# Selective scan layer: third token tile of each state scaled by ScalarE, summed on TensorE in bursts of four states

**Profile.** The page is one execution under the profiler, slowest core; times in us unless marked ns, Lnnn a source line. Parts: engine busy times, 40 slices in busy tenths (PEclk is TensorE's granted clock), DMA queues, the critical chain, the costliest instruction groups (busy, mean ns, idle before and its releaser), DMA issues.

```text
span 8947.2 us, 108351 instructions
## 1 busy us (share of the span) xinstructions
PE 7033.3 (79%) x32552; PEld 4394.3 (49%) x32552; DVE 7982.4 (89%) x9948; ACT 5727.5 (64%) x8532; POOL 6922.9 (77%) x6468
## 2 busy tenths in 40 slices
PE   5777778878778788787877778787787887788786
PEld 4444445545445445444544445454454554445444
DVE  5998998998998998989989989989989989899896
ACT  1666666666666666666666666666666666666664
POOL 1787877877877877778877878878778777787776
PEclk7899999999999999999999999999999999999998
DMA  5111111111111111111111111111111111111111
GB/s 177 40 39 48 43 41 46 46 41 46 43 41 46 41 46 46 38 46 48 39 46 43 41 48 44 41 46 43 41 48 42 42 46 38 46 48 38 46 41 31
DMA packets 415259, 415.10 MB, mean 46 GB/s; under 512 B 280642, under 2 KB 347587, under 8 KB 414676
## 3 DMA queue, kind: packets, MB, share of 16 engines
q1 hardware_dynamic: 414676, 408.16, 14.9%
HBM read 372.45 MB, written 35.65 MB: 46 GB/s over the span
## 4 chain that ended last, share of the span: by engine, by line
PE 36%; DVE 27%; issue 20%; ACT 13%; POOL 3%; DVEq 1%; DMA 1%; SPq 0%; POOLq 0%; ACTq 0%
DVE h L1047 12%; PE ps L498 10%; DVE y L1060 8%; PE ps L563 4%; PE ps L506 4%; ACT ps L748 3%; PE ps L482 3%; PE ps L550 3%; ACT hs L757 3%; PE ps L530 3%; POOL dbu L880 2%; PE ps L464 2%; DVE ps L1034 2%; DVE st L1092 2%; PE ps L454 2%
## 5 line engine op out<-in xcount | busy, mean ns | idle before, releaser
L880 POOL TENSOR_TENSOR dbu<-du,bb 128x512 f32<-128x512 f32 x4096 | 5164.4, 1275 | 1380.3 <-DVE h L1047 1370.9
L1047 DVE TENSOR_TENSOR_SCAN h<-ps,carry,dbu 128x512 f32<-128x512 f32 x3072 | 3863.7, 1272 | 377.0 <-ACT ps L748 367.0
L498 PE MATMUL ps<-cst,h 128*128 128x128 f32 x16384 | 2723.0, 293 | 1743.3 <-ACT hs L757 1071.1
L748 ACT ACTIVATE ps<-delta,a_neg 128x512 f32<-128x512 f32 x4096 | 2805.8, 688 | 1841.3 <-DVE h L1047 1834.5
L498 PEld LDWEIGHTS ps<-cst,h 128*128 128x128 f32 x16384 | 1985.6, 149 | 3515.6 <-ACT hs L757 1508.5
L1060 DVE SCALAR_TENSOR_TENSOR y<-ps,cs,y 128x512 f32<-128x512 f32 x2880 | 2103.0, 730 | 232.7 <-PE ps L498 223.9
L1047 DVE TENSOR_TENSOR_SCAN h<-ps,dbu 128x512 f32<-128x512 f32 x1024 | 1225.1, 1211 | 166.9 <-ACT ps L748 165.5
L454 PE MATMUL ps<-xn,w_in 128*128 128x512 f32 x2048 | 1151.6, 647 | 8.2 <-DVE v L1034 6.3
L506 PE MATMUL ps<-hs,cst 128*128 128x512 f32 x2048 | 1057.9, 598 | 0.0
L757 ACT ACTIVATE hs<-ps,cs 128x512 f32<-128x512 f32 x1024 | 688.2, 672 | 11.4 <-PE ps L498 11.4
L550 PE MATMUL ps<-h,w_f 128*128 128x512 f32 x1024 | 567.7, 639 | 0.9 <-ACT h L782 0.9
(11 more groups left out here) (102 smaller groups left out, 7421.1 us busy)
## 6 DMA issues: line engine op xcount, KB each, us to landing
bb<-b_rows SPq DMA_DIRECT2D x512, 512.0 KB, 3.7
xt<-in_x SPq DMA_DIRECT2D x64, 512.0 KB, 4.1
xw<-in_x SPq DMA_DIRECT2D x128, 256.0 KB, 5.2
out<-xt SPq DMA_DIRECT2D x128, 256.0 KB, 3.5
u<-in_x SPq DMA_DIRECT2D x8, 2048.0 KB, 9.2
sz<-in_x SPq DMA_DIRECT2D x8, 2048.0 KB, 9.7
b_rows<-xd SPq DMA_DIRECT2D x64, 32.0 KB, 3.8
w_in<-in_win_t SPq DMA_DIRECT2D x1, 1024.0 KB
```

The source lines that it names most:

```text
L498: mm = pe.transpose(turned_bank(n, q)[:, j * P:(j + 1) * P], state(c, n)[:, j, q * P:(q + 1) * P], ident)
L748: act.activation(decay_bank(s), delta[:, par(c), j, :], ACT.Exp, scale=a_neg[:, j, n:n + 1]).then_inc(da_set, 1)
L880: pool.tensor_tensor(dbu[:, n % 2, j, :], du[:, j, :], bb[:, g % 2, r, :], ALU.mult).then_inc(dbu_set, 1)
L1047: dve.tensor_tensor_scan(state(c, n)[:, j, :], decay_bank(s), dbu[:, n % 2, j, :], 0.0 if at_start(c) else carry[:, n, j:j + 1], ALU.mult, ...
```

**Starting point.**

- median of 3 executions: 8948.53 us (8942.66 to 8953.27)
- the profiled execution: time: 8948.96 us
- the profiled execution: span: 8947.2 us
- VectorE busy: 7982.4 us (89%)
- TensorE matmul busy: 7033.3 us (79%)
- TensorE weight load busy: 4394.3 us (49%)
- GpSimd busy: 6922.9 us (77%)
- ScalarE busy: 5727.5 us (64%)
- mean granted TensorE clock: 0.941

**Reference program.**

```python
def step(h, inp):
    d_t, B_t, C_t, u_t = inp
    dA = jnp.exp(d_t[..., None] * A)
    h = dA * h + (d_t * u_t)[..., None] * B_t[:, None, :]
    y = jnp.einsum('bdn,bn->bd', h, C_t)
    return (h, y)
...
y = ys.transpose(1, 0, 2) + xi * Dp
y = y * jax.nn.silu(z)
return y @ out_proj_w.T
...
h = h + mamba(h, ...)
h = layer_norm(h, norm1_g, norm1_b)
y = jax.nn.relu(h @ ffn1_w.T + ffn1_b)
y = y @ ffn2_w.T + ffn2_b
h = layer_norm(h + y, norm2_g, norm2_b)
```

**Change tried.** Of the four token tiles of a state, VectorE now adds two (0 and 1), in steps s = 5 and 7 of every state's turn. The tiles are turned in the order 0, 2, 1, 3. Tile 2 is scaled by ScalarE into one of five buffers, and TensorE turns the scaled tiles back and sums them in PSUM, four states in a burst, into a shared bank. Three bursts of a chunk are flushed into yq2 (the first by ScalarE, two by VectorE) and the fourth stays in PSUM. Tile 3 is summed in the same way, state by state, with transposes in place of one matmul through the identity. D u is added on TensorE through a diagonal matrix, the gate moves from GpSimd to VectorE and reads PSUM, and the residuals are added with transposing matmuls. B is spread over the partitions one state at a time into three buffers, in place of two states into two. The places of the front, back and end in the 64 steps, and their banks, are set anew.

```diff
-QV = 3
+QV = 2
+TURN = (0, 2, 1, 3)
+NKEPT = 5
+NBB = 3
+GROUP = 4
+BURSTS = NS // GROUP - 1
...
# TensorE
-            def turn_h(c, n, q):
-                if q == 0:
+            def turn_h(c, n, i):
+                q = TURN[i]
+                if i == 0:
                     wait(pe, scanned, c, STEPS, 4 * n + 4)
...
+                    wait(pe, summed, c, NS * QV, QV * n)
+                elif i == 1:
+                    wait(pe, scaled, c, NS, n)
+                elif i == 2:
+                    wait(pe, summed, c, NS * QV, QV * n + 1)
                 else:
-                    wait(pe, scaled, last, NS, k // Q + 1)
+                    wait(pe, kept_tile, c, NS, n + 1)
...
-            def sum_last_tile(c, n):
+            def turn_back(dst, src, j, first):
+                return pe.matmul(dst[:, j * P:(j + 1) * P], src[:, j * P:(j + 1) * P], ident, is_transpose=True,
+                                 start=first, stop=False, skip_group_check=True)
+
+            def add_skip(dst, c, q):
+                for j in range(JB):
+                    mm = pe.matmul(dst[:, j * P:(j + 1) * P], d_diag[:, j, :], u[:, par(c), j, q * P:(q + 1) * P],
+                                   start=False, stop=(j == JB - 1), skip_group_check=True)
+                return mm
+
+            def sum_last(c, n):
                 wait(pe, scaled, c, NS, n + 1)
...
-                pe.matmul(ps[:, YS0, :], ident, hs[:, n % 2, :], start=(n == 0), stop=(n == NS - 1)
-                          ).then_inc(y_summed, 1)
+                for j in range(JB):
+                    mm = turn_back(ps[:, YS0, :], hs[:, n % 2, :], j, n == 0 and j == 0)
+                mm.then_inc(y_summed, 1)
+
+            def burst(c, k, i):
+                a = NS * number(c) + GROUP * k + i
+                wait(pe, kept_tile, c, NS, GROUP * k + i + 1)
+                kind, g = ("burst", k) if k < BURSTS else ("back", K_Y2)
+                if i == 0:
+                    bank_free(kind, g, c)
+                for j in range(JB):
+                    mm = turn_back(shared_bank(kind, g), hs2[:, a % NKEPT, :], j, i == 0 and j == 0)
+                mm.then_inc(burst_piece, 1)
+
+            def skip_kept(c):
+                dst = back_bank(K_Y2)
+                wait(pe, flushed, c, BURSTS, BURSTS)
+                pe.matmul(dst, ident, yq2[:, :], start=False, stop=False, skip_group_check=True)
+                add_skip(dst, c, TURN[1]).then_inc(back_mm, 1)
...
-            def turn_y(c, j):
+            def turn_y(c, q):
...
+                for j in range(JB):
+                    turn_back(back_bank(K_YT + q), y[:, par(c), q, :], j, j == 0)
+                add_skip(back_bank(K_YT + q), c, q).then_inc(back_mm, 1)
...
                         mm = pe.matmul(dst[:, r * DM + f * P:r * DM + (f + 1) * P], xres[:, f, q * P:(q + 1) * P],
-                                       ident, start=False, stop=(f == FB - 1))
+                                       ident, is_transpose=True, start=False, stop=(f == FB - 1))
...
-            XI_AT = (2, 3, 8, 9, 16, 17, 18, 19)
-            YT_AT = (10, 11, 13, 14)
-            Z_AT = (20, 21, 22, 23, 24, 25, 26, 27)
-            OUT_AT = (27, 28, 29, 30, 31, 32, 33, 34)
+            XI_AT = (2, 3, 13, 14, 15, 16, 17, 18)
+            Y2_AT = (8, 9, 10, 11)
+            Z_AT = (19, 20, 22, 23, 24, 25, 27, 28)
+            OUT_AT = (28, 29, 30, 31, 32, 33, 34, 35)
...
+            BURST_AT = (21, 22, 23, 24, 41, 42, 43, 44, 54, 55, 56, 57)
...
# ScalarE
+            def keep_tile(c, n):
+                a = NS * number(c) + n
+                wait(act, turned, c, STEPS, 4 * n + 2)
+                if a >= NKEPT:
+                    act.wait_ge(burst_piece, a - NKEPT + 1)
...
+                act.activation(hs2[:, a % NKEPT, :], turned_bank(1), ACT.Identity,
+                               scale=cs[:, par(c), TURN[1], n:n + 1]).then_inc(kept_tile, 1)
...
-            def keep_y(c):
...
+            def flush_first(c):
+                wait(act, burst_piece, c, NS, GROUP)
+                wait(act, back_mm, after(c, -1), GB, K_Y2 + 1)
+                act.activation(yq2[:, :], shared_bank("burst", 0), ACT.Identity).then_inc(flushed, 1)
...
# GpSimd
-            def gate(c, j):
-                wait(pool, skip_set, c, JB, j + 1)
-                wait(pool, silu_set, c, 2, 2)
-                pool.tensor_tensor(u[:, par(c), j, :], u[:, par(c), j, :], sz[:, par(c), j, :],
-                                   ALU.mult).then_inc(gated, 1)
...
# VectorE
+            def flush(c, k):
+                wait(dve, burst_piece, c, NS, GROUP * (k + 1))
+                wait(dve, flushed, c, BURSTS, k)
+                dve.tensor_tensor(yq2[:, :], shared_bank("burst", k), yq2[:, :], ALU.add).then_inc(flushed, 1)
...
-            def skip(c, j):
...
-                dve.scalar_tensor_tensor(out=w, in0=w, scalar=d_par[:, j:j + 1],
-                                         in1=shared_bank("back", K_YT + j),
-                                         op0=ALU.mult, op1=ALU.add).then_inc(skip_set, 1)
+            def gate(c, q, k):
...
+                src = ps[:, YS0, :] if k == K_Y3 else shared_bank("back", k)
+                dve.tensor_tensor(tokens(u[:, par(c), :, :], q), blocks(src), tokens(sz[:, par(c), :, :], q),
+                                  ALU.mult).then_inc(gated, 1)
...
-                    n, q = (s - LAG) // Q, (s - LAG) % Q
-                    if q < QV and n >= 0 and "scan" in parts:
-                        add_state(c, n, q)
+                    if s % 2 == LAG % 2:
+                        n, q = (s - LAG) // 4, (s - LAG) % 4 // 2
+                        if n >= 0 and "scan" in parts:
+                            add_state(c, n, q)
...
+                    if s in (46, 59) and "scan" in parts: flush(c, 1 + (s - 46) // 13)
```

More of the change, by code:

```diff
@@ L38 @@
 FIRST_LOOPED = 2
-NGB = 2
-GROUPS = NS // NGB
 NDA = 2
@@ L58 @@
 GF = 16
-K_YT, K_OUT, K_N1T, K_FF1, K_FF2 = 0, 4, 6, 8, 12
+K_Y3, K_YT, K_Y2, K_OUT, K_N1T, K_FF1, K_FF2 = 0, 1, 3, 4, 6, 8, 12
 GB = 14
@@ L104, in layer_kernel @@
         d_par = sb("d_par", [P, JB])
+        d_diag = sb("d_diag", [P, JB, P])
         w_out = sb("w_out", [P, JB, DM])
@@ L127, in layer_kernel @@
         du = sb("du", [P, JB, T])
-        bb = sb("bb", [P, 2, NGB, T])
+        bb = sb("bb", [P, NBB, T])
         b_rows = nc.dram_tensor("b_rows", [2, NS, T], F32).ap()
@@ L133, in layer_kernel @@
         hs = sb("hs", [P, 2, DI])
+        hs2 = sb("hs2", [P, NKEPT, DI])
+        yq2 = sb("yq2", [P, DI])
         carry = sb("carry", [P, NS, JB])
-        y = sb("y", [P, 2, Q, DI])
+        y = sb("y", [P, 2, QV, DI])
         xres = sb("xres", [P, FB, T])
@@ L147, in layer_kernel @@
         rrow = group_avg
-        xw = sb("xw", [P, FB, T])
+        xw = ff[:, 0:FB, :]
         o = xt[:, :, :].rearrange("p (f a) d -> p f (a d)", f=FB)
@@ L170, in layer_kernel @@
         dt_set, sp_set = sem("dt_set"), sem("sp_set")
-        bb_in, b_stored = [sem(f"bb_in{k}") for k in range(2)], sem("b_stored")
+        bb_in, b_stored = [sem(f"bb_in{k}") for k in range(NBB)], sem("b_stored")
         du_set, dbu_set = sem("du_set"), sem("dbu_set")
         da_set, scanned, carried, turned, summed = (sem(n) for n in ("da_set", "scanned", "carried", "turned", "summed"))
-        scaled, y_summed, y_set = sem("scaled"), sem("y_summed"), sem("y_set")
-        rdiag_set, rrow_set, skip_set, gated = sem("rdiag_set"), sem("rrow_set"), sem("skip_set"), sem("gated")
+        scaled, y_summed, kept_tile, burst_piece, flushed = (
+            sem(n) for n in ("scaled", "y_summed", "kept_tile", "burst_piece", "flushed"))
+        rdiag_set, rrow_set, gated = sem("rdiag_set"), sem("rrow_set"), sem("gated")
         ln_step, root_step, h1_set, ff_set, affine_step, o_set, resid_step = (
@@ L240, in state, with number, turned_bank, tokens @@
             return h[:, (NS * (2 * i + k) + n) % NH, :, :]
-        def turned_bank(n, q):
-            return ps[:, HT0 + (JB * n + q) % NHT, :]
+        def number(c):
+            i, k = c
+            return 2 * i + k
+        def turned_bank(i):
+            return ps[:, HT0 + i % NHT, :]
+        def tokens(t, q):
+            return t[:, :, q * P:(q + 1) * P]
+        def blocks(bank):
+            return bank.rearrange("p (j t) -> p j t", j=JB)
         def decay_bank(s):
@@ L292, in load_residual @@
                 wait(sp, resid_step, c, 3, 0)
+                wait(sp, back_mm, c, GB, GB)
                 for f in range(FB):
@@ L308, in keep_b, with spread_b @@
                 sp.dma_start(b_rows[par(c)], xd[0:NS, :]).then_inc(b_stored, 16)
-            def spread_b(c, g):
-                if g == 0:
+            def spread_b(c, n):
+                a = NS * number(c) + n
+                if n == 0:
                     wait(sp, b_stored, c, 16, 16)
[L314 to L317, removed]
+                wait(sp, dbu_set, c, STEPS, JB * (n - NBB + 1))
```

(138 more changed lines are left out.)

42 lines of the change are left out of this document (16 added, 26 removed).

**Forecast.** The prediction took VectorE to set the pace for most of a chunk: three quarters of its 10.2 us relief, 7.65 us, times 64 chunks is 490 us less, so 8460 us, between 8270 and 8700.

**Outcome.** New time over old: 0.9294, so faster.

The kernel after takes 8314.9 us (median of 4, 8313.22 to 8319.86), against 8947.02 us before: a ratio of 0.9294 (95% interval 0.9278 to 0.931), 632 us less.

The account below looks back on a forecast made before the run.

Parts of the forecast that it names:

- the sum: Whole kernel: three quarters of VectorE's 10.2 us a chunk, 7.65 us, times 64 chunks, is 490 us less, giving 8460 us.
- VectorE loses 10.2 us a chunk: VectorE, per chunk: 16 additions of 731 ns leave, two flushes priced alike come, gate replaces skip about evenly; 10.2 us less.
- VectorE sets the pace in three quarters of a chunk, so three quarters of its relief shows: Most of a chunk: VectorE, busy 33.56 of 34 us in 4434 to 4468, sets the pace; 7.65 of 10.2 us counted.
- In the quarter where TensorE is full there is no gain: Stretch 4502 to 4536, TensorE busy 30.20 us: cheaper last sums and residuals pay for the burst, no gain counted.
- TensorE gains 6.8 us a chunk and becomes the fullest engine: TensorE, per chunk: added transposes and D u, less copies and residual passes, net 6.8 us more; at 113.8 fullest by little.
- ScalarE gains 10.8 us a chunk: ScalarE, per chunk: 16 added evictions of 672 ns, 10.8 us more, reaching 99.6 us busy.
- GpSimd loses the gate: GpSimd, busy 107.1 us a chunk before: the gate leaves it; no size was given.
- The other side: TensorE still waits 27.2 us a chunk and its 6.8 more add 435 us, about 9385 us; slower had chance 0.11.

**Why the forecast came out near, and which steps of it missed.**

The forecast was 8460 us, between 8270 and 8700; measured are 8314.9. The direction and the range held, the path to it did not in three steps, and that the sum came out near is luck: the sum gives 490 us to the tile taken off VectorE, which was worth 263, and an edit that the sum does not hold was worth 404.

The main cause has two parts that need each other. One is that VectorE no longer adds the third tile. The other is that ScalarE scales the fourth tile one step earlier in its program, an edit among the re-planned places that the cut of the diff does not show and the prediction did not see. With that step put back alone, the new kernel takes 8718.9 us, so 404 of the 632 us hang on it. With three tiles on VectorE again and the rest new, it takes 8578.3 us, so 263 hang on the tile. The two add to more than 632 because each is worth more with the other. In the kernel before, the earlier scaling alone gave 216 us, cutting VectorE's third addition from 512 to 32 columns alone gave 60, and both gave 445.

| kernel | time us | VectorE busy | VectorE idle | TensorE's transposes idle until the scaling of tile 3 |
|---|---|---|---|---|
| before | 8947 | 7982 | 965 | 1071 |
| before, third addition cut short | 8880 | 7553 | 1327 | 1094 |
| before, scaling earlier | 8726 | 7927 | 803 | 281 |
| before, both | 8497 | 7488 | 1007 | 277 |
| after, scaling later | 8719 | 7400 | 1312 | 1148 |
| after, three tiles on VectorE | 8578 | 7897 | 674 | 137 |
| after | 8315 | 7344 | 969 | 146 |

Idle is the profiled span less the busy time. The table says how it works: an earlier scaling takes idle time from VectorE, and less work on VectorE gives part of it back as idle time. With the earlier scaling in place, TensorE's transposes wait above all for VectorE's additions: 851 us in the old kernel, 1178 in the new one with three tiles on VectorE, 434 in the new one. Then about half of VectorE's relief shows: 230 of 439 us in the old kernel, 263 of 553 in the new one. Before and after have the same idle time by chance.

Point by point:

- **VectorE loses 10.2 us a chunk.** Right: 638.6 us over 64 chunks is 10.0.
- **VectorE sets the pace in three quarters of a chunk, so three quarters of its relief shows.** This is the step that failed. VectorE was busy 33.56 of 34 us in a stretch, but taking 429 us of work from it in the old order gave 60 us: its idle time grew by 362. TensorE hands tiles to VectorE and ScalarE through a ring of two PSUM banks, in program order, and VectorE with less to do waited longer. The hint lay in a row that was read: of the 53.7 us that the transposes sat idle in two chunks, 33.0 ended with ScalarE's scaling. The sum took that row for a price only.
- **In the quarter where TensorE is full there is no gain.** Nearly so, and mis-sized. By the starts of VectorE's scans, on average over chunks 16 to 39, the 14 steps of this stretch (50 to 63) took 32.7 us before and 31.3 after, and the other 50 steps 103.0 and 94.9. So this stretch gave 1.4 of the 9.5 us that a chunk got shorter. Its low VectorE share came in good part from ScalarE's table loads and softplus, during which no decay is made: VectorE sat idle 3.92 us there before and 3.46 us after, and elsewhere in the stretch it had room to get faster.

The two stalls, from the timelines of before and then of after:

```profile
4511.60 1.28 DVE L1047 TENSOR_TENSOR_SCAN h<-ps,carry,dbu 128x512 f32<-128x512 f32 x1 [3.92 <-ACT ps L748]
```

```profile
4437.02 1.28 DVE L1116 TENSOR_TENSOR_SCAN h<-ps,carry,dbu 128x512 f32<-128x512 f32 x1 [3.46 <-ACT ps L806]
```

- **TensorE gains 6.8 us a chunk and becomes the fullest engine.** Mis-sized: its busy time rose by 25.9 us in all, 0.4 a chunk, and VectorE stays the fullest (7344 us for 7059). The prices came from busy times of groups, and those overlap: the groups of TensorE sum to 8188 us before, where the engine is busy 7033, and their sum rose by 283 us. Doubling the transposes of tile 2 in the new kernel, 670 us at such prices, cost 74 us, at a granted clock that rose from 0.939 to 0.975. The Trainium skill says of the share of matmul busy time that it "is not a good measure of how close you are to roofline", because pipelined instructions look smaller in the trace (Perfetto Trace Analysis, Identifying the Most-Contended Engine). No run here measures the distance to the roofline.
- **ScalarE gains 10.8 us a chunk.** About right: 609.4 us over 64 chunks is 9.5, and an eviction took 675 ns for the 672 assumed.
- **GpSimd loses the gate.** It was given no part of the sum, rightly: with the gate back on GpSimd the new kernel takes 8317 us.
- **The other side: TensorE waits as long as before, and the time goes to 9385 us.** Its mechanism was the right worry, its price was not. With the old place of the scaling the new kernel's transposes do wait as long for it (1148 us, 1071 before), and the time is 8719 us, still below the kernel before.

What stays open is what the rest of the change gives. D u on TensorE, the sums and residuals by transposes, and the new places of the projections were not tried one by one. The kernel before with the earlier scaling and the kernel after with three tiles on VectorE differ by these and by the gate and the spreading of B, and by 148 us; the kernel before with the earlier scaling and the short additions is 182 us above the kernel after.

**What to carry to other kernels.**

A busy share of 33.56 of 34 us in a stretch did not make VectorE the engine to relieve first: look first at which wait holds the ring that feeds it, and ask in a diff of "re-planned places" for each hand-off what stands ahead of it in its engine's program. Putting a bank's eviction ahead of an instruction that waits for another engine was worth more here than moving 1024 instructions of 0.73 us off the busiest engine: 404 us against 263 in the new kernel, as each is undone alone. Equal idle times before and after do not show a fixed idle time: cut the work in the old order, without the hand-off edit, and see.

**What the runs showed of the hardware.**

Doing the transposes of tile 2 twice, with nothing else changed, raised TensorE's mean granted clock from 0.939 to 0.975 of full, and the time by 74 us. Full is 2.4 GHz, and the means mix stretches at 2.4 and at 1.2 GHz. In the stretch from 4400 to 4640 us the kernel after has

```profile
4400.00:4640.00 240.00, 206.81 (x1137) 147.63 (x1136) 215.97 (x266) 186.26 (x280) 193.11 (x186) 0.93 0.16 48
```

and with the doubled transposes

```profile
4400.00:4640.00 240.00, 210.75 (x1247) 152.14 (x1245) 213.29 (x259) 187.36 (x281) 194.24 (x189) 0.99 0.17 47
```

How much of the small price is the clock's was not separated. On VectorE, in the old kernel with the third addition cut short, an addition from PSUM on 32 columns took 230 ns where the one on 512 columns took 733 ns, so a sixteenth of the columns left almost a third of the time.
